# SiLU after the convolution: ScalarE's Silu in place of a tanh and a VectorE product, in chunks 1 to 3

### Which function is being tuned?

```python
h = _layernorm(x) * (1 + ca) + sa
proj = jnp.einsum('blh,ph->blp', h, in_proj_w)           # 2048 tokens, 256 -> 1024
u, gate = jnp.split(proj, 2, axis=-1)
conv = jax.lax.conv_general_dilated(uc, conv_w, ...)     # 4 taps over time, 512 channels
u = jax.nn.silu(conv + conv_b[None, :, None])            # the step that is changed
ssm_p = jnp.einsum('bdl,pd->blp', u, x_proj_w)
dt_r, Bm, Cm = jnp.split(ssm_p, [RANK, RANK + STATE], axis=-1)
dt = jax.nn.softplus(dt_r @ dt_proj_w.T + dt_proj_b)
# per step, for each of 16 states:
state = exp(dt_t * A) * state + (dt_t * u_t) * B_t
y_t = sum over states of state * C_t
y = (y + u * D) * silu(gate); attn = y @ out_proj_w.T
# then a residual, a second layernorm, and a mixture of 64 experts (top 8) and a shared one
```

### Which lines change?

For blocks 0 to 3 of chunks 1 to 3, ScalarE applies Silu with scale 2 to the bank and writes u; the Tanh into tmp_b and VectorE's operation are gone. Chunk 0 keeps the old form.

```diff
@@ scalar, pre_piece
                     if k == tanh_slot:
                         sca.wait_ge(conv_ready, c * DB + b + 1)
-                        nc.scalar.activation(tmp_b[:, b, :], ps[:], ACT.Tanh).then_inc(u_th_ready, 1)
+                        nc.scalar.activation(u[:, b, :], ps[:], ACT.Silu, scale=2.0).then_inc(u_ready, 1)
@@ vector, pre_piece
-                for b in range(DB):
-                    _, _, conv_slot, _, u_slot = conv_slots(c, b)
-                    ps = piece_bank(c * ROUND + KH + b)
-                    if k == u_slot:
-                        dve.wait_ge(u_th_ready, c * DB + b + 1)
-                        v.scalar_tensor_tensor(u[:, b, :], tmp_b[:, b, :], 1.0, ps[:], ALU.add, ALU.mult) \
-                            .then_inc(u_ready, 1)
```

### What did one profiled run look like?

How to read it: one execution, slowest core, us unless ns; L and a number is a source line. 1 busy time by engine, 2 the same in 40 slices (tenths; PEclk the granted TensorE clock), 3 DMA queues, 4 the chain that set the end, 5 groups by cost and what they waited for, 6 DMA issues and landing times.

```text
span 1080.7 us, 10596 instructions
## 1 busy us (share of the span) xinstructions
PE 960.3 (89%) x2386; PEld 430.8 (40%) x2392; DVE 897.2 (83%) x1241; ACT 401.3 (37%) x643; POOL 639.2 (59%) x531
## 2 busy tenths in 40 slices
PE   7855776876999999968999999979999999999997
PEld 3322222442434444623434444524444464444443
DVE  5899999999999888899999898899999964434443
ACT  3533455342543644333444634344444311111111
POOL 0187889577878885287878884499999900000000
PEclk8888889987999999987999999999999999999998
DMA  4112112043544444343543543335555423343441
GB/s 162 52 43 59 55 59 71 16 152 100 166 137 137 136 150 136 117 137 92 157 140 129 163 140 121 109 126 181 168 172 178 135 96 113 128 125 122 135 131 49
DMA packets 84497, 129.46 MB, mean 120 GB/s; under 512 B 11740, under 2 KB 32860, under 8 KB 84324
## 3 DMA queue, kind: packets, MB, share of 16 engines
q1 hardware_dynamic: 84144, 128.41, 37.8%
q10 hardware_dynamic: 308, 0.54, 0.2%
HBM read 126.01 MB, written 2.90 MB: 119 GB/s over the span
## 4 chain that ended last, share of the span: by engine, by line
PE 60%; DVE 28%; issue 7%; ACT 3%; DMA 1%; DVEq 0%; SPq 0%; ACTq 0%
PE bank L1397 17%; PE bank L1375 17%; PE bank L1386 17%; DVE states L999 10%; DVE d_bu L984 7%; PE bank L1437 2%; DVE bank L951 2%; PE bank L1346 1%; DVE bank L1016 1%; DVE act L1007 1%; PE bank L1279 1%; PE bank L1313 1%; PE bank L1477 1%; PE bank L1370 1%; PE bank L1353 1%
## 5 line engine op out<-in xcount | busy, mean ns | idle before, releaser
L484 POOL TENSOR_TENSOR prod<-states,c_repl 128x512 f32<-128x512 f32 x256 | 351.2, 1377 | 117.6 <-DVE states L999 113.3
L999 DVE TENSOR_TENSOR_SCAN states<-bank,carry,d_bu 128x512 f32<-128x512 f32 x248 | 312.1, 1272 | 3.9 <-DVE d_bu L984 2.2
L621 ACT ACTIVATE bank<-dt,a_neg 128x512 f32<-128x512 f32 x256 | 176.2, 690 | 298.5 <-DVE states L999 298.1
L1375 PE MATMUL bank<-h_moe,w_gu 128*128 128x512 f32 x512 | 248.4, 608 | 17.2 <-DVE inter L1026 16.7
L1386 PE MATMUL bank<-h_moe,w_gu 128*128 128x512 f32 x512 | 245.0, 601 | 19.6 <-DVE bank L1016 19.6
L493 POOL TENSOR_TENSOR y<-y,prod 128x512 f32<-128x512 f32 x192 | 251.6, 1310 | 16.2
L1397 PE MATMUL bank<-inter,w_down 128*128 128x512 f32 (+1 forms) x528 | 250.0, 596 | 1.4 <-DVE inter L1026 1.4
L635 ACT ACTIVATE act<-bank 128x512 f32<-128x512 f32 x132 | 78.4, 594 | 252.2 <-PE bank L1375 225.8
L1386 PEld LDWEIGHTS bank<-h_moe,w_gu 128*128 128x128 f32 x512 | 97.6, 192 | 145.6 <-issue 115.9
L1375 PEld LDWEIGHTS bank<-h_moe,w_gu 128*128 128x128 f32 x512 | 94.6, 193 | 150.3 <-issue 139.1
L1397 PEld LDWEIGHTS bank<-inter,w_down 128*128 128x128 f32 (+1 forms) x528 | 100.7, 192 | 125.7 <-issue 125.2
(11 more groups left out here) (160 smaller groups left out, 622.6 us busy)
## 6 DMA issues: line engine op xcount, KB each, us to landing
w_gu<-pair_w SPq DMA_DIRECT2D x132, 256.0 KB, 2.7
w_rep<-w_scratch SPq DMA_DIRECT2D x264, 128.0 KB, 3.0
w_down<-pair_w SPq DMA_DIRECT2D x132, 128.0 KB, 2.6
b_rep<-bc_scratch SPq DMA_DIRECT2D x64, 256.0 KB, 3.7
c_repl<-bc_scratch SPq DMA_DIRECT2D x64, 256.0 KB, 3.8
x_tok<-x_in SPq DMA_DIRECT2D x4, 512.0 KB, 3.6
out_dram<-x_mid SPq DMA_DIRECT2D x4, 512.0 KB, 2.9
w_in<-in_proj SPq DMA_DIRECT2D x1, 1024.0 KB, 6.8
```

The source lines that it names most:

```text
L484: nc.gpsimd.tensor_tensor(prod[:, r, e, :], states[:, hf, d, :], c_repl[:, hf, :], ALU.mult).then_inc(prod_done[hf], 1)
L621: nc.scalar.activation(da_bank(p, i, e)[:], dt[p % 2][:, d, :], ACT.Exp, scale=a_neg[:, d, bass.ds(i * HALVES + c // 2, 1)]).then_inc(da_r ...
L999: v.tensor_tensor_scan(states[:, hf, d, :], da_bank(p, i, e)[:], d_input[:, e, :], carry[:, d, bass.ds(i * HALVES + hf, 1)], ALU.mult, ALU ...
L1375: last = mm(gate_ps[q][:], w_gu[:, s, k * 2 * P:k * 2 * P + P], h_moe[:, k, :], start=(k == 0), stop=(k == KH - 1))
```

### How long did it take before?

| | before |
|---|---|
| median of three runs | 1086.25 us (1083.63 to 1086.38) |
| the profiled execution's own time | 1082.57 us |
| its span | 1080.7 us |
| TensorE busy | 960.3 us, 89% |
| VectorE busy | 897.2 us, 83% |
| ScalarE busy | 401.3 us, 37% |
| GpSimd busy | 639.2 us, 59% |
| mean granted TensorE clock | 0.956 of full speed |
| L560, Tanh for u, ScalarE | x12, 7.0 us |
| L943, u, VectorE | x12, median 680 ns (673 to 681) |

### What happened to the run time?

About level: a run takes 0.3% more time than it did.

| | before | after |
|---|---|---|
| median of 11 runs each | 1084.25 us (1083.47 to 1086.38) | 1088.26 us (1085.89 to 1089.45) |
| ratio after / before | | 1.003, 95% interval 1.002 to 1.0041 |
| profiled execution's own time | 1082.57 us | 1089.45 us |
| its span | 1080.7 us | 1087.6 us |
| VectorE busy | 897.2 us | 892.6 us |

The three runs of the kernel before that were known ahead of the prediction are among its eleven. The change costs 0.3%, 3.3 us by the ratio and 4.0 us by the medians. The two profiled executions are 6.9 us apart, more than the medians: the one after is the slowest of its eleven, and the one before is faster than all of its eleven.

A forecast was written before the change was run, and what follows sets the result against it. VectorE, running without a gap, was taken to set the pace where the change acts. Eight blocks in chunks 1 and 2 lose 4.8 us, four under chunk 0's scan gain 1.2: +3.6 us, 1090 us, range 1084 to 1096.

The forecast's parts named there:

- The total and the direction: Whole kernel: +3.6 us, 1090 us, range 1084 to 1096, with slower by over 0.3% the likeliest outcome.
- Slower by over 0.3%: Whole kernel: the outcome that the change makes it slower by over 0.3%, chance 0.53.
- within 0.3%: Whole kernel: the outcome that its time stays within 0.3% of the time before, chance 0.34.
- 24 loads of 1.283 us: ScalarE: Silu needs its own table, one load before it and one before the next Exp, 31 us, mostly idle time.
- Chunks 1 and 2, +0.6 us a block: Decay behind load, Silu, copy of B, load: ready near 560.5 us, scan started at 559.92; eight blocks lose +4.8 us.
- Chunk 0, -0.3 us a block: Under chunk 0's scan, no copy: decay ready near 114.7 us, scan could begin at 114.4, not 115.00; four blocks, -1.2 us.
- twelve of them are worth 7.1 us if nothing else moves: VectorE: one operation removed per block, the scan behind it starting 0.59 us after it; twelve blocks gain 7.1 us.
- the case that no load appears: Strongest way to the other side: Silu shares a table with Exp and Tanh, the 7.1 us are kept, 1079 us.

### Why was the prediction right?

The change acts at twelve blocks: four are worked on beside chunk 0's scan, four beside chunk 1's and four beside chunk 2's. Beside them ScalarE writes the decays (an Exp) that VectorE's scans read, and in chunks 1 and 2 also a copy of B that VectorE's product d_bu reads, and d_bu feeds the scan.

**The main cause** of the 0.3% loss is the function-table loads: Silu does not share a table with Exp and Tanh, so each of the twelve Silus brings two loads of 1.283 us. With a Tanh in Silu's place and the VectorE operation likewise gone, the kernel took 1081.66 us against 1083.83 before; with the Silu and the VectorE operation kept, 1092.23. The loads cost 8.4 us, the removal alone gives back 2.2, and both together measured +4.0 us by the medians. The two do not add up (8.4 - 2.2 = 6.2). In the traces of chunks 1 and 2 the removal is worth 0.29 us at each of eight blocks when the loads are there (a loss of 0.94 with the operation, of 0.65 without it), 2.3 us in all, and only 1.2 us when they are not, since then a second path over TensorE takes the rest (below). That is 1.1 of the missing 2.2 us; the other half is not explained, and the medians are no surer than that (the loss of the loads alone has an interval of 6.7 to 10.5).

**The total and the direction** were right: 1090 us was forecast, a loss of 3.6 us, and 1088.26 us was measured, a loss of 3.3 to 4.0. The forecast started from 1086.25 us, the median of three runs, and the median of eleven is 1084.25; that is why the total came out lower though the loss did not. Slower by over 0.3% had the chance 0.53 and within 0.3% had 0.34; the measured ratio, 1.003 (1.002 to 1.0041), lies on the line between the two.

**24 loads of 1.283 us:** right in number and length. The Trainium skill, page "ScalarE: Activation LUTs", section "Table sets: the hidden batching unit", says that sets are loaded whole and that the set of exp also holds tanh. By that, Exp and Tanh alternate without a load, and the trace agrees: with a Tanh in Silu's place the twelve pairs are gone, as they are absent before the change. The same page's section "What ACT_TABLE_LOAD costs" adds a drain of about 1380 ns to each load, 2.66 us a switch. The trace does not agree: the load starts 0.02 us after the operation ahead of it, and the decay starts 0.02 us after the load has ended (563.05 + 1.28 to 564.35).

**Chunks 1 and 2, +0.6 us a block:** right, in mechanism and size; +0.65 was measured at each of the eight, 5.2 us in all. The forecast added load, Silu, copy of B, load and decay behind the decay before them and had the last one ready 4.39 us later, about 0.6 us after the scan that needs it had started. The trace has the five in this order, and they take 4.41 us (560.63 to 565.04); the forecast's 0.55 for the copy stands in no row, the copy ended 0.49 us behind the operation ahead of it, and the small gaps make up for it. The decay is what the scan waits for in the end, as forecast. What the forecast left out is that VectorE is idle earlier too, for 0.84 us ahead of d_bu, the product that needs the copy of B. This changes nothing here, where only 0.22 us of waiting for the decay are left behind it, but it is the whole price where the VectorE operation is kept.

**Chunk 0, -0.3 us a block:** the size was right, -0.31, and that was luck, since its reason was not. I reckoned that the late decay, ready near 114.7 us, would eat half of the 0.59 us. In fact the first load is over while ScalarE still waits for the convolution, and both decays end 0.6 us before the scan starts. The missing half goes to VectorE itself: the scan now stands right behind d_bu, whose result it needs, and waits 0.20 us for it, with 0.08 us of overlap lost; before, the removed operation filled that wait. The run with a Tanh in Silu's place, which has no loads, shows the same -0.31 and the same 0.20 us, so the loads take nothing here. The change made for chunk 1 alone, whose blocks are all worked on under chunk 0's scan, measured 0.1% faster (0.02 to 0.19%).

**The term that was mis-sized** is what the removed VectorE operation is worth: "twelve of them are worth 7.1 us if nothing else moves", 0.59 us each. It rested on VectorE alone setting the pace. With the loads away the removal measured 2.2 us. In chunk 0 it is 0.31 a block for the reason above. In chunks 1 and 2 it is 0.60 once over the four blocks of each: a scan and the pair's two products on VectorE, TensorE's four product groups (7.1 us), ScalarE's two operations and the convolution form a path whose period is 13.41 us, as long as VectorE's own gapless work, and without the operation the convolution waits 0.52 us for it. Two runs show this. With half of u's input projection left out in the kernel without the operation each block keeps 0.6 us, and its period is 12.79 us (1077.0 us in all); the same shortening in the kernel before takes 0.02 us off the period of 13.41 and nothing off the time (1085.31 against 1083.94). The sum came out right all the same, because it was taken from when the decay would be ready, and not as 7.1 less a price. The forecast for the case that no load appears, 1079 us, rests on the 7.1 and was about 5 us too good.

**The profiled execution** is 6.9 us slower, and the twelve blocks account for 4.0 of it. Of the rest 1.0 us comes at once between two scans, at 723.2 and 725.6 us before and 729.1 and 732.5 us after, where the change does nothing: the window from 715 to 735 us had a granted clock of 0.83 after and 1.00 before. The other 1.9 us come ahead of the first block and between one chunk's blocks and the next one's. Most of it, 1.7 us, falls into two windows in which both traces have stretches at half clock (1.2 instead of 2.4 GHz), at different places: 200 to 270 us, with a granted clock of 0.85 before and 0.83 after, and 480 to 515 us, with 0.80 in both. These 2.9 us are not in the medians' difference, and I do not put them down to the change.

### What carries over to other kernels?

A new function on ScalarE is priced by its neighbours: look up which table the functions before and after it use, and count the load in front of the first operation behind it that another engine waits for. An engine without gaps is not proof that its work alone sets the pace: look for a place where it waited once, at the first of a row of like blocks, since there a second path shows its length, and look whether its operations start just behind the end of another engine's (0.03 us here) at the later blocks too. An operation between two dependent ones on the same engine hides the hand-over, so taking it out gives less than its length (0.31 of 0.59 us under chunk 0's scan).

### What did the runs show of the hardware?

- A switch of tables took the 1.283 us of the load and 0.02 us on either side of it.
- A table load did not wait for what its operation waits for. Under chunk 0's scan the load for the Silu ran at 109.52 us, while the convolution that the Silu needs ended at 111.01, so this load was hidden. The load for a decay at 111.66 us was hidden only because the decay was not yet wanted. It is not so everywhere: the load that follows the Ln at the end of a chunk (L635) began only behind a wait for a product, 1.2 us each time.
- A scan right behind the d_bu that it reads waited 0.20 us for it, on the same engine. The kernel before has 11 such waits, 2.2 us in all, and the change has 15, 3.0 us: one more for each block under chunk 0's scan, where the operation between the two is gone. The runs without the operation show the same 0.20 us there.
- Less work on TensorE did not make the kernel before faster. With half of u's input projection left out in chunks 2 and 3 the trace has granted clocks of 0.93 (320 to 345 us), 0.91 (540 to 560 us) and 0.81 (715 to 735 us) where the kernel before has 1.00. The engine had 46, 35 and 33 products in these windows instead of 51, 41 and 39. That the missing products are what lowered the clock is not shown: in the third window the edit leaves none out, and the kernel after, with all its products, has 0.83 there; the run without the VectorE operation has the same part left out, and a mean clock of 0.957, with 0.956 in the kernel before.
